# Moving a ScalarE table load by one slot, and four small transposes with their copy from a layer's seam into its first expert slots

## The diff under test

The four transposes of `comb1` no longer stand in the fifth seam slot (into the second bank of `p_hid`) but behind the first expert matmul, into `p_acc1`. ScalarE's copy to `combT1` moves from the fifth seam slot to the second expert slot, behind that slot's gelu; the Gelu table load stays in the fifth seam slot. The second expert matmul no longer waits for the copy; instead the first matmul of expert 1 into `p_acc1` does. The store of `combT1` and the load of the spread rows come one slot later in the DMA queue's order. The Exp table load moves from behind the last gelu to the following slot.

```diff
--- before.py
+++ after.py
@@ -640,29 +640,29 @@
             ln = norm_pe(n1, q * NL + l, src, (n1.src_ready, q * NL + l + 1), logits, (lambda: mean_of_two(n)) if l else None)
             for s_ in range(5):
                 next(ln)
-                if s_ == 4:
-                    pe.wait_ge(g_comb, n + 1)
-                    for j in range(B):
-                        mm = nc.tensor.transpose(p_hid[0:E1, 1, j * P:(j + 1) * P], comb1[:, j, :], ident[:, :])
-                    mm.then_inc(g_combT, 1)
                 yield
             pe.wait_ge(n1.out_done, q * NL + l + 1)
             for v in range(UN + 2):
                 if v < UN:
                     if v >= 2:
                         pe.wait_ge(g_gelu, n * UN + v - 1)
-                    if v == 1:
-                        pe.wait_ge(g_combT_taken, n + 1)
                     if v % FB == 0:
                         pe.wait_ge(w1_loaded[v // FB], 16 * (n + 1))
                     nc.tensor.matmul(p_hid[:, v % 2, :], w1[:, v // FB, (v % FB) * P:(v % FB + 1) * P], xhat[:, :],
                                      start=True, stop=True).then_inc(g_h, 1)
+                if v == 0:
+                    pe.wait_ge(g_comb, n + 1)
+                    for j in range(B):
+                        mm = nc.tensor.transpose(tile(p_acc1, j)[0:E1, :], comb1[:, j, :], ident[:, :])
+                    mm.then_inc(g_combT, 1)
                 if v >= 2:
                     w = v - 2
                     e, f = w // FB, w % FB
                     pe.wait_ge(g_gelu, n * UN + w + 1)
                     if f == 0:
                         pe.wait_ge(w2_loaded[e], 16 * (n + 1))
+                    if f == 0 and e == 1:
+                        pe.wait_ge(g_combT_taken, n + 1)
                     if f == 0 and e >= 2:
                         pe.wait_ge(g_weighted, n * E1 + e - 1)
                     nc.tensor.matmul((p_misc1, p_acc1)[e % 2][:, :], w2[:, e, f, :], hid1[:, w % 2, :],
@@ -702,10 +702,6 @@
                 if s_ == 2:
                     choose_act(n, arg1, tanh1, g_arg, g_tanh)
                 if s_ == 4:
-                    act.wait_ge(g_combT, n + 1)
-                    if n:
-                        act.wait_ge(g_comb_stored, 16 * n)
-                    nc.scalar.copy(combT1[:, :], p_hid[0:E1, 1, :]).then_inc(g_combT_taken, 1)
                     act.preload_act_table(ACT.Gelu)
                 yield
             for v in range(UN + 2):
@@ -715,8 +711,13 @@
                         act.wait_ge(g_y, n * UN + v - 1)
                     nc.scalar.activation(hid1[:, v % 2, :], p_hid[:, v % 2, :], ACT.Gelu,
                                          bias=b1f[:, l * UN + v:l * UN + v + 1]).then_inc(g_gelu, 1)
-                    if v == UN - 1 and l < L - 1 and q + 3 < NCH:
-                        act.preload_act_table(ACT.Exp)
+                if v == 1:
+                    act.wait_ge(g_combT, n + 1)
+                    if n:
+                        act.wait_ge(g_comb_stored, 16 * n)
+                    nc.scalar.copy(combT1[:, :], p_acc1[0:E1, :]).then_inc(g_combT_taken, 1)
+                if v == UN and l < L - 1 and q + 3 < NCH:
+                    act.preload_act_table(ACT.Exp)
                 yield
         yield from norm_act(n1, q * NL + L)
 
@@ -1410,10 +1411,10 @@
             n = q * L + l
             for v in range(LAYER):
                 w = v - 5
-                if w == 0:
+                if w == 1:
                     sp.wait_ge(g_combT_taken, n + 1)
                     sp.dma_start(comb1_dram[n % 2], combT1[:, :]).then_inc(g_comb_stored, 16)
-                if w == 1:
+                if w == 2:
                     sp.wait_ge(g_comb_stored, 16 * (n + 1))
                     if n:
                         sp.wait_ge(g_weighted, n * E1)
```

## What the kernel has to compute

```python
def _moe_layer(x, rw, rb, g, b, w1, b1, w2, b2):          # x is 4 x 1024 x 128
    logits = jnp.einsum('bsh,he->bse', x, rw) + rb
    probs = jax.nn.softmax(logits, axis=-1)
    vals, idx = jax.lax.top_k(probs, K)                    # K = 2 of E = 4
    vals = vals / vals.sum(axis=-1, keepdims=True)
    xhat = ...                                             # normalized x
    xe = xhat[None] * g[:, None, None, :] + b[:, None, None, :]
    h = jax.nn.gelu(jnp.einsum('ebsh,ehf->ebsf', xe, w1) + b1[:, None, None, :], approximate=False)
    y = jnp.einsum('ebsf,efh->ebsh', h, w2) + b2[:, None, None, :]
    expert_out = x[None] + y
    comb = jnp.einsum('bsk,bske->bse', vals, jax.nn.one_hot(idx, E, dtype=x.dtype))
    return jnp.einsum('bse,ebsh->bsh', comb, expert_out)
...
x = _layernorm(x + _L0_attn_ref(x, ...))                   # Mamba: h = exp(delta * A) * h + drive
x = _layernorm(x + _L0_ffn_ref(x, ...))                    # 16 experts and a shared one
x = _layernorm(x + _L1_attn_ref(x, ...))                   # LSTM, positional attention
x = _layernorm(x + _L1_ffn_ref(x, ...))                    # four times _moe_layer
```

## Baseline

| what | before |
|---|---|
| time, median of 3 runs | 3092.1 us |
| lowest and highest | 3081.5 and 3093.77 us |
| the profiled execution, its own time | 3086.11 us |
| span of the profile | 3084.3 us |
| TensorE matmuls busy | 2499.1 us (81%) |
| VectorE busy | 1895.2 us (61%) |
| ScalarE busy | 1388.6 us (45%) |
| GpSimd busy | 1009.1 us (33%) |
| mean granted TensorE clock | 0.819 |

### One profiled run, no edit

One profiled execution on the slowest core, in us unless ns is written; L12 is line 12 of the kernel. 1 busy time (PEld: TensorE's weight loads), 2 busy tenths in 40 slices (PEclk: granted clock), 3 DMA queues, 4 the chain that ended last, 5 costly groups with the idle time before them and its releaser, 6 DMA issues.

```text
span 3084.3 us, 30776 instructions
## 1 busy us (share of the span) xinstructions
PE 2499.1 (81%) x7208; PEld 1264.3 (41%) x7208; DVE 1895.2 (61%) x6569; ACT 1388.6 (45%) x4624; POOL 1009.1 (33%) x913
## 2 busy tenths in 40 slices
PE   5677864498987998689978989699878996899598
PEld 1233432344434444444434444444344444444444
DVE  5585884467766777576756776577765555444422
ACT  3324334345544554455544554455544444444233
POOL 4343473034432554244523543244520002000200
PEclk8797556579895999698987999689978996788699
DMA  4232431022220332023311321123201210111021
GB/s 122 81 89 70 120 96 32 1 70 87 93 63 23 97 99 65 29 85 88 93 46 39 101 89 59 29 80 96 86 18 57 69 59 14 42 62 55 11 82 58
DMA packets 111774, 204.70 MB, mean 66 GB/s; under 512 B 14799, under 2 KB 24422, under 8 KB 111592
## 3 DMA queue, kind: packets, MB, share of 16 engines
q1 hardware_dynamic: 111592, 202.75, 22.1%
HBM read 195.36 MB, written 7.34 MB: 66 GB/s over the span
## 4 chain that ended last, share of the span: by engine, by line
PE 43%; DVE 28%; ACT 14%; issue 7%; POOL 1%; DVEq 0%; POOLq 0%; ACTq 0%
PE p_hid L658 8%; PE p_turn L907 7%; DVE state L1210 6%; PE p_misc L668 4%; ACT cell_t L921 4%; DVE cell L937 3%; DVE add_c L934 3%; PE p_acc L668 3%; DVE weighed L1219 3%; PE p_misc L354 2%; DVE p_turn L931 2%; PE p_gate L465 2%; DVE hist L942 2%; ACT cand L918 2%; PE p_turn L477 1%
## 5 line engine op out<-in xcount | busy, mean ns | idle before, releaser
L907 PEld LDWEIGHTS p_turn<-hist,w_hh 22*128 22x128 f32 x2048 | 371.8, 225 | 1144.2 <-DVE hist L942 1007.8
L907 PE MATMUL p_turn<-hist,w_hh 22*128 22x4 f32 x2048 | 457.2, 291 | 420.8 <-DVE hist L942 403.3
L658 PE MATMUL p_hid<-xhat,w 128*128 128x512 f32 x1024 | 581.1, 651 | 0.9 <-ACT hid L716 0.7
L921 ACT ACTIVATE cell_t<-cell 20x4 f32<-20x4 f32 x1024 | 207.7, 203 | 701.0 <-DVE cell L937 701.0
L931 DVE SCALAR_TENSOR_TENSOR p_turn<-p_turn,cell 20x4 f32<-20x4 f32 x1024 | 170.6, 167 | 502.8 <-ACT p_turn L917 480.9
L1137 POOL TENSOR_TENSOR drive<-du,rows 128x512 f32<-128x512 f32 x256 | 455.8, 1780 | 65.2 <-DVE p_turn L1210 28.5
L716 ACT ACTIVATE hid<-p_hid,b1f 128x512 f32<-128x512 f32 x512 | 351.6, 687 | 242.8 <-PE p_misc L668 151.6
L388 POOL TENSOR_TENSOR n_rstd<-n_var,minus_half 128x4 f32<-128x4 f32 x56 | 62.0, 1108 | 1092.8 <-DVE n_var L376 1092.8
L1156 POOL TENSOR_TENSOR y<-y,weighed 128x512 f32<-128x512 f32 x192 | 242.4, 1263 | 449.0 <-DVE weighed L1219 448.4
L942 DVE SCALAR_TENSOR_TENSOR hist<-p_turn,cell_t 20x4 f32<-20x4 f32 x1024 | 162.8, 159 | 275.5 <-ACT cell_t L921 275.5
L917 ACT ACTIVATE p_turn<-p_turn 96x4 f32<-96x4 f32 x1024 | 157.8, 154 | 346.1 <-PE p_turn L907 343.0
(11 more groups left out here) (218 smaller groups left out, 3302.8 us busy)
## 6 DMA issues: line engine op xcount, KB each, us to landing
rows<-rows_dram SPq DMA_DIRECT2D x128, 512.0 KB, 5.1
w<-w_dram SPq DMA_DIRECT2D x128, 256.0 KB, 2.7
w<-in_w2T SPq DMA_DIRECT2D x128, 256.0 KB, 2.7
comb_b<-comb_dram SPq DMA_DIRECT2D x64, 512.0 KB, 4.7
rows<-comb_dram SPq DMA_DIRECT2D x128, 128.0 KB, 2.9
w<-in_w1T SPq DMA_DIRECT2D x16, 256.0 KB, 2.7
w_dram<-w SPq DMA_DIRECT2D x16, 256.0 KB, 2.2
out_xT<-result SPq DMA_DIRECT2D x8, 256.0 KB, 2.5
```

Source lines behind the costliest of these rows:

```text
L658: nc.tensor.matmul(p_hid[:, v % 2, :], w1[:, v // FB, (v % FB) * P:(v % FB + 1) * P], xhat[:, :], start=True, stop=True).then_inc(g_h, 1)
L907: nc.tensor.matmul(gate_bank(i)[:, :, t:t + 1], w_hh[:, :], before, start=False, stop=False, skip_group_check=True).then_inc(gates_done, 1)
L921: nc.scalar.activation(cell_t[64:64 + PE_, :], cell[32:32 + PE_, :], ACT.Tanh, scale=0.5).then_inc(cell_tanh, 1)
```

## A guess before measuring

Whichever of TensorE, ScalarE and VectorE holds up the LSTM loop passing them in each slot was taken as the bound. Table load 13.5 us plus seams 8 us gave 21 us off 3092, so 3071 us, range 3054 to 3088.

## Measured

About level: a run takes 0.18% less time than it did.

| what | before | after |
|---|---|---|
| median, 20 executions each | 3090.45 us | 3084.57 us |
| lowest and highest | 3081.5 and 3093.77 us | 3079.34 and 3087.4 us |
| ratio, 95% interval | | 0.9982 (0.9975 to 0.9988) |
| profiled execution, its span | 3086.11 us, 3084.3 us | 3082.13 us, 3080.3 us |
| mean granted TensorE clock of that profile | 0.819 | 0.809 |

The change makes the kernel faster by 0.18%, some 6 us. 21 us were forecast.

A forecast was written before the change was run, and what follows sets the result against it.

The forecast's parts named there:

- The Exp table load: Slot after a layer's last gelu: moving 15 loads one slot later returns nearly all of VectorE's 0.93 us idle, 13.5 us.
- ScalarE's part of the seam: Seam before the next tanh: without transposes and copy ScalarE is ready over 1 us sooner; net 0.25 us x 32, 8 us.
- TensorE still does the same transposes, now one slot later: Seam: TensorE had only 0.54 us idle left before the following LSTM matmul, so at most about 0.5 us comes back.
- The later comb rows: Comb rows come a few us later but are needed five slots on, so they stay off the path.
- The strongest way to the other side: Transposes and copy in TensorE-bound slots, uncovered without scan: each seam loses 0.6 us (19 us), table gives 13.5 us; 3098 us.

## Afterwards

### Why the prediction was wrong by 15 us, and where it was right

The forecast was 3071 us, 21 us less; measured were 3084.57 us, 6 us less. The main cause is the new place of the four transposes on TensorE. With the change whole but the transposes left in the fifth slot of the seam (the five slots of norm, router and choice of experts ahead of a layer's experts), the kernel took 3070.22 us (ratio 0.9934, 0.9916 to 0.9951), against 0.9982 (0.9975 to 0.9988) for the change as made. This one step costs 0.48%, about 15 us, and that is as much as lies between forecast and measurement. That 3070.22 us fall so near to 3071 us is partly chance, as the second point shows.

Point by point:

- **The Exp table load, forecast 15 x 0.9 = 13.5 us: right.** The load stood behind the last gelu and made the next LSTM step late; one slot on, VectorE's add and weighing cover it. The trace shows the slot concerned 13.5 us shorter in all, and with the table load alone moved the kernel took 3077.34 us, ratio 0.9950 (0.9933 to 0.9967). The Trainium skill, "ScalarE: Activation LUTs", section "What ACT_TABLE_LOAD costs", gives about 1283 ns for the load and some 1380 ns of draining on top of it. The 1283 ns agree with all 15 loads of the trace. The draining is not seen here: in the trace of the kernel before a load started at 1498.21 us, 0.02 us after the gelu ahead of it ended, and the next copy started at 1499.50 us, 0.01 us after the load's end.

- **ScalarE's part of the seam, forecast as a small gain in each of 32 seams: right in sign, near in size by chance.** The forecast had ScalarE free sooner without the transposes' wait and the copy, and took 0.25 us a seam, 8 us in all. With copy and store moved and the transposes left in the seam, the kernel took 3088.18 us, ratio 0.9979 (0.9963 to 0.9995), 6.5 us less. But the gain isn't spread over the seams: in the trace the four layers of chunk 6 are 10.9 us shorter (216.2 to 205.3 us), and in no other stretch is a gain beyond what two traces differ by.

- **The step that failed: "TensorE still does the same transposes, now one slot later".** The forecast took from this only that less than 0.5 us of the gain comes back in a seam; its sum has no cost for the new place. The amount of work is the same, but the place is not. In the seam the transposes ran while TensorE had to wait for `xhat`, the layer's normalized input from VectorE, in any case; behind the first expert matmul they stand in front of the LSTM's matmul and of the second expert matmul. In the second layer of the last chunk, from the end of `xhat` to the first second-stage matmul, this made 5.76 us of 4.35 us, with 0.78 us in which TensorE idles for `xhat`; with the transposes early it was 3.91 us. Over the four layers of that chunk the averages are 5.21, 3.96 and 3.82 us. Transposes and copy moved together, without the table load, took 3103.72 us: ratio 1.0036 (1.0022 to 1.0050), 11 us more, where 8 us less had been forecast.

- **Why one seam misled.** The forecast was read off one seam of chunk 2, where scan and `layer0` run beside the layers, and multiplied by 32. There the change is a gain: VectorE's wait fell from 1.72 to 0.49 us. Over the chunks with a scan the late place of the transposes shows no cost. It costs some 11 us in chunk 6, where only the LSTM runs beside the layers, and 7.1 us in chunk 7, where nothing does. In chunk 6 a wait of 2.23 us for ScalarE turned into one of 2.72 us one slot later, in which TensorE came late with the LSTM's matmul.

- **The clock enlarges it.** In one seam of chunk 6 the granted clock was 0.50, 0.50 and 0.66 in three successive stretches with the whole change, and 0.55, 1.00 and 1.00 with the transposes early, so the expert matmuls of two more slots ran at 1.2 GHz. Over the four layers of that chunk the same 569 matmuls kept TensorE busy for 201.33 us at a granted clock of 0.84 with the whole change, and for 187.88 us at 0.91 with the transposes early. The Trainium skill, "TensorE: Matmul & The Clock Gate", section "What's actually happening", names 1.2 and 2.4 GHz as the two states of this clock, set by how busy the array has recently been. The two levels agree with the rows, and what sets them is not tested here.

- **How the loss divides into order and clock stays open.** An estimate from the rows: in the last two chunks the late transposes hold up the next matmul by 0.86 to 0.99 us at the half clock, which is some 7 us over the eight seams, out of some 18 us. But that time cannot be taken as a fixed price. Made twice at the late place, the transposes cost 0.22% more over the whole kernel (3092.19 us), and nothing in the last two chunks: chunk 6 took 212.9 us instead of 216.1 us, at a granted clock of 0.87 instead of 0.84, and chunk 7 took 158.3 us instead of 158.4 us.

- **The later comb rows, forecast to stay off the path: right.** No wait of VectorE for these rows stands in the waits of the kernel after; its largest wait for a DMA is that of the kernel before (18.3 us of GpSimd for the scan's rows).

- **The strongest way to the other side** was put as a loss of 0.6 us per seam in slots bound by TensorE, 3098 us. Its mechanism was in part the true one, but the copy is no cause, and the loss was 11 us over the 32 seams, 0.35 us each on average.

### What to carry to other kernels

Work that fills an engine's wait is free only where it stands: before moving it, look at what the engine does next, and whether the work will stand in front of something that others wait for. When a step recurs in stretches with different company, read one of each kind and weigh them by count; here the least loaded stretches, the last two chunks, decided the change. A freed wait is worth following for two slots, since it may turn into a wait for another engine.

### What the runs showed of the hardware that was not expected

- The kernel before ran in 3083.33 to 3104.65 us over 28 executions, and its time goes with the mean granted TensorE clock: 3083.4 us at 0.819, 3104.65 us at 0.810, correlation -0.92, about 1.9 us per 0.001. So two single executions of this kernel can differ by 0.3% and more without any change to it. The sum over one kind of slot (13.47 us for the table load, the same in every pair of traces) is steadier than the span.
- The same four transposes took 1.06 us at the half clock and 0.60 us at the full one, with the next matmul starting 0.99 and 0.43 us behind their start. Most of the early ones ran at the half clock (median 421 ns each, the late ones 273 ns), and the early place was still the better one.
